# Batch norm of a graph network layer: sums taken during the expert read-back, scale and shift applied tile by tile in the next stage

**Profile.** One profiled execution on the slowest core, in us unless ns is written; L12 is line 12 of the kernel. 1 busy time (PEld: TensorE's weight loads), 2 busy tenths in 40 slices (PEclk: granted clock), 3 DMA queues, 4 the chain that ended last, 5 costly groups with the idle time before them and its releaser, 6 DMA issues. The chain is left out here.

```text
span 5980.8 us, 94889 instructions
## 1 busy us (share of the span) xinstructions
PE 4687.8 (78%) x22327; PEld 3436.0 (57%) x22327; DVE 3715.2 (62%) x11366; ACT 1919.0 (32%) x5997; POOL 3716.5 (62%) x3976
## 2 busy tenths in 40 slices
PE   3577777776499996677777767667777699999998
PEld 2554444445299995444444445444333478888887
DVE  8746666665812115555555554555555589999997
ACT  0142222222022221422222233221000477777775
POOL 0157777772066663377777746777777467777771
PEclk9999999996699998899999988999677799999998
DMA  6045555554099995355555555666555478888884
GB/s 175 16 131 147 148 147 148 147 147 91 9 352 337 334 340 140 99 148 147 148 147 147 147 105 165 200 198 199 157 157 157 75 238 260 259 259 261 259 260 102
DMA packets 694295, 1062.44 MB, mean 178 GB/s; under 512 B 212573, under 2 KB 534187, under 8 KB 693106
## 3 DMA queue, kind: packets, MB, share of 16 engines
q0 software_dynamic: 180864, 480.03, 30.7%
q1 hardware_dynamic: 506279, 565.44, 29.8%
q10 hardware_dynamic: 6700, 12.04, 0.7%
HBM read 826.26 MB, written 236.47 MB: 178 GB/s over the span
## 5 line engine op out<-in xcount | busy, mean ns | idle before, releaser
L713 POOL DMA_INDIRECT agg_msg<-table,agg_idx x2496 | 2361.7, 946 | 760.5 <-issue 664.3
L745 DVE TENSOR_TENSOR acc<-acc,bank 125x256 f32 x2496 | 1052.1, 422 | 999.0 <-PE bank L826 941.7
L826 PE MATMUL bank<-agg_msg,agg_hots 128*125 128x257 f32 (+1 forms) x3328 | 1085.9, 422 | 528.3 <-DMA agg_msg<-table,agg_idx 343.6
L826 PEld LDWEIGHTS bank<-agg_msg,agg_hots 128*125 128x125 f32 x3328 | 546.7, 194 | 1059.8 <-DVE agg_hots L733 574.6
L1707 POOL DMA_INDIRECT tp_src<-table,tp_idx x832 | 805.8, 969 | 294.9 <-issue 251.9
L1721 ACT ACTIVATE tp_hots<-tp_hot,tp_weight 128x125 f32<-128x125 f32 x2496 | 813.5, 390 | 275.6 <-PE bank L1738 239.6
L826 PE MATMUL bank<-agg_msg,acc 128*125 128x256 f32 x1664 | 656.6, 503 | 290.6 <-DMA agg_msg<-table,agg_idx 214.9
L1738 PEld LDWEIGHTS bank<-tp_msg,tp_hots 128*125 128x125 f32 x4992 | 680.7, 189 | 47.1
L1738 PE MATMUL bank<-tp_msg,tp_hots 128*125 128x128 f32 x4992 | 685.4, 274 | 0.0
L826 PEld LDWEIGHTS bank<-agg_msg,acc 128*125 128x125 f32 x1664 | 317.8, 230 | 628.2 <-DVE acc L733 431.2
L854 ACT ACTIVATE agg_made<-bank,agg_made 128x128 f32<-128x128 f32 x786 | 289.0, 368 | 1180.8 <-PE bank L809 1169.7
(11 more groups left out here) (293 smaller groups left out, 6235.1 us busy)
## 6 DMA issues: line engine op xcount, KB each, us to landing
tp_weight<-edge_rows SPq DMA_DIRECT2D x832, 130.0 KB
edge_rows<-agg_made SPq DMA_DIRECT2D x262, 390.0 KB, 3.8
acc<-in_L_w_laid_dram SPq DMA_DIRECT2D x162, 512.0 KB
acc<-in_L_gnn_w_dram SPq DMA_DIRECT2D x162, 512.0 KB
kept_hots<-acc SPq DMA_DIRECT2D x208, 252.0 KB, 2.7
tp_hot<-kept_hots SPq DMA_DIRECT2D x208, 252.0 KB
agg_msg<-table,agg_idx POOLq DMA_INDIRECT x2496, 2.8
table<-tab_out SPq DMA_DIRECT2D x40, 560.0 KB
```

The costliest lines, as they stand in the source:

```text
L713: pool.indirect_dma_start(out=msg[PER * g + r][:, 0:D], out_offset=None, in_=table[:, :], in_offset=bass.IndirectOffsetOnAxis(ap=idx[g][:, ...
L745: dve.tensor_tensor(row, row, bank[0:P, 0:D], ALU.add).then_inc(s_add, 1)
L826: pe.matmul(net.bank[w % BANKS][0:P, 0:sums], hot[w % HOTS][:, 0:P], msg[w][:, :], start=True, stop=True).then_inc(s_sum, 1)
```

**Starting point.**

| what | value |
| --- | --- |
| median of 3 runs | 5984.43 us (5983.42 to 5992.99) |
| profiled execution, whole time | 5982.46 us |
| its span in the profile | 5980.8 us |
| busy in the span: TensorE matmul, VectorE, ScalarE, GpSimd | 4687.8, 3715.2, 1919.0, 3716.5 us |
| read-back, from its first load to the next phase | 2286.0 to 2345.1 us |
| batch norm | 2345.1 to 2414.7 us |
| table stage of layer 1 | 2414.7 to 2484.7 us |

**Reference program.**

```python
y = x + core                      # core: the two experts' rows of each node, weighted by its gates
mean = jnp.mean(y, axis=0)
var = jnp.mean((y - mean) ** 2, axis=0)
out0 = (y - mean) * jax.lax.rsqrt(var + BN_EPS) * gamma + beta
...
x = x + out0                      # residual
h = jnp.maximum(_layernorm(x, axis=-1), 0.0)      # layer 1 begins
```

**Change tried.** The batch norm phase is removed; its work is spread over the two phases beside it.

In the read-back, SP now issues all loads, k = 0 and k = 1 of each group in turn, and at the end gamma and beta. TensorE averages the first tile's rows; VectorE keeps that as `center` and, after the ten adds of each group, subtracts it from the five tiles in place. ScalarE squares each centred tile into a ring of SQ = 10, and TensorE sums both the centred tile (bank 1) and its square (bank 2) over the nodes. After the last tile VectorE makes mean and variance of the centred values, ScalarE the root, and VectorE two rows that stay in SBUF: `bn_scale` = gamma / root and `bn_shift` = beta - mean x scale.

In the table stage of layer 1, `normed=True` puts three VectorE steps ahead of each tile's statistics: multiply the tile's sums by `bn_scale`, add `bn_shift` to the tile of `net.x`, add the scaled sums to it. GpSimd clears the tile's sums after that, tile by tile, in place of the one memset. The waits name VectorE's own semaphores; the leads are 16, 16 and 15.

```diff
 table_stage(..., after=None, normed=False):
+        s_shifted, s_scaled = ph.sem("shifted"), ph.sem("scaled")
...
             def _(pool):
                 if clear is not None:
                     pool.memset(clear, 0.0).then_inc(s_clear, 1)
+                if normed:
+                    for t in range(T):
+                        pool.wait_ge(s_updated, t + 1)
+                        pool.memset(node_row(acc, t), 0.0).then_inc(s_clear, 1)
...
+                def scale_sums(t):
+                    row = node_row(acc, t)
+                    dve.tensor_tensor(row, row, net.bn_scale[:, :], ALU.mult).then_inc(s_scaled, 1)
+
+                def shift(t):
+                    row = node_row(net.x, t)
+                    dve.tensor_tensor(row, row, net.bn_shift[:, :], ALU.add).then_inc(s_shifted, 1)
+
+                def add_sums(t):
+                    dve.wait_ge(s_scaled, t + 1)
+                    dve.wait_ge(s_shifted, t + 1)
+                    row = node_row(net.x, t)
+                    dve.tensor_tensor(row, row, node_row(acc, t), ALU.add).then_inc(s_updated, 1)
+
                 def measure(t):
-                    if by is not None:
+                    if by is not None or normed:
                         dve.wait_ge(s_updated, t + 1)
...
                 steps = ((14, measure), (13, gather), (11, norm))
+                if normed:
+                    steps = ((16, scale_sums), (16, shift), (15, add_sums)) + steps
...
         with net.phase("take") as ph:
-            R, wide = 4, STORE * D
+            R, wide, SQ = 4, STORE * D, 10
...
+            sq = free[:, 2 * R * wide:2 * R * wide + SQ * D].rearrange("p (t d) -> p t d", d=D)
+            center, gamma, beta, mean = (ph.sb(name, [P, D]) for name in ("center", "gamma", "beta", "mean"))
...
+            first, sums, squares = net.bank[0], net.bank[1], net.bank[2]
                 @block.sync
                 def _(sp):
                     for g in range(T // STORE):
-                        load_group(sp, g, 0)
+                        for k in (0, 1):
+                            if g >= R:
+                                sp.wait_ge(s_y[k], STORE * (g - R + 1))
+                            for of in SPREAD:
+                                sp.dma_start(got[g % R][k][of], tiles_of(outb, k * T + STORE * g)[of]).then_inc(s_got[g % R][k], 16)
+                    sp.dma_start(gamma[:, :], row_of(a["L0_gnn_gamma"])).then_inc(s_w, 16)
+                    sp.dma_start(beta[:, :], row_of(a["L0_gnn_beta"])).then_inc(s_w, 16)
                 @block.scalar
                 def _(act):
-                    for g in range(T // STORE):
-                        load_group(act, g, 1)
+                    for t in range(T):
+                        act.wait_ge(s_yc, t + 1)
+                        if t >= SQ:
+                            act.wait_ge(s_sums, t - SQ + 1)
+                        act.activation(sq[:, t % SQ, :], xm[:, t, :], ACT.Square).then_inc(s_sq, 1)
+                    act.wait_ge(s_var, 1)
+                    act.activation(net.bn_scale[:, :], net.bn_scale[:, :], ACT.Sqrt).then_inc(s_root, 1)
+                @block.tensor
+                def _(pe):
+                    pe.wait_ge(s_y[1], 1)
+                    pe.matmul(first[0:P, 0:D], net.ones[0:P, 0:P], xm[:, 0, :], start=True, stop=True).then_inc(s_first, 1)
+                    for t in range(T):
+                        pe.wait_ge(s_yc, t + 1)
+                        pe.matmul(sums[0:P, 0:D], net.ones[0:P, 0:P], xm[:, t, :], start=(t == 0), stop=(t == T - 1))
+                        pe.wait_ge(s_sq, t + 1)
+                        pe.matmul(squares[0:P, 0:D], net.ones[0:P, 0:P], sq[:, t % SQ, :], start=(t == 0),
+                                  stop=(t == T - 1)).then_inc(s_sums, 1)
                 @block.vector
...
+                        if g == 0:
+                            dve.wait_ge(s_first, 1)
+                            dve.tensor_scalar(center[:, :], first[0:P, 0:D], 1.0 / P, None, ALU.mult).then_inc(s_center, 1)
+                            dve.wait_ge(s_center, 1)
+                        for t in range(STORE * g, STORE * g + STORE):
+                            dve.wait_ge(s_y[1], t + 1)
+                            dve.tensor_tensor(xm[:, t, :], xm[:, t, :], center[:, :], ALU.subtract).then_inc(s_yc, 1)
+                    step = Chain(dve, s_step)
+                    scale, shift = net.bn_scale[:, :], net.bn_shift[:, :]
+                    dve.wait_ge(s_sums, T)
+                    step(dve.tensor_scalar(mean[:, :], sums[0:P, 0:D], 1.0 / N, None, ALU.mult))
+                    step(dve.tensor_tensor(scale, mean[:, :], mean[:, :], ALU.mult))
+                    step(dve.scalar_tensor_tensor(scale, squares[0:P, 0:D], 1.0 / N, scale, ALU.mult, ALU.subtract))
+                    dve.tensor_scalar(scale, scale, 0.0, BN_EPS, ALU.max, ALU.add).then_inc(s_var, 1)
+                    dve.wait_ge(s_root, 1)
+                    step(dve.reciprocal(scale, scale))
+                    dve.wait_ge(s_w, 32)
+                    step(dve.tensor_tensor(scale, scale, gamma[:, :], ALU.mult))
+                    step(dve.tensor_tensor(shift, mean[:, :], scale, ALU.mult))
+                    dve.tensor_tensor(shift, beta[:, :], shift, ALU.subtract)
-                @block.tensor
-                def _(pe):
-                    for t in range(T):
-                        pe.wait_ge(s_y[1], t + 1)
-                        pe.matmul(net.bank[0][0:P, 0:D], net.ones[0:P, 0:P], xm[:, t, :], start=(t == 0), stop=(t == T - 1))
-def batch_norm(net):
...
 def gnn_kernel(nc, a, out):
...
-        experts(net, tokens, outb)
-        batch_norm(net)
-        table_stage(net, "tab1", table1, whole_w(a["L1_w_neigh_t"]), relu_norm, two_products, None, clear=sums)
+        with ExitStack() as norm:
+            net.bn_scale, net.bn_shift = (norm.enter_context(nc.sbuf_tensor(name, [P, D], F32))
+                                          for name in ("bn_scale", "bn_shift"))
+            experts(net, tokens, outb)
+            table_stage(net, "tab1", table1, whole_w(a["L1_w_neigh_t"]), relu_norm, two_products, None, normed=True)
```

More of the change, by code:

```diff
@@ L930, in table_stage @@
 def table_stage(net, tag, table, load, stage, products, scale, make_w=None, by=None, keep=True, clear=None,
-                clear_sums=False, init=False, after=None):
+                clear_sums=False, init=False, after=None, normed=False):
     RING = 2 * STORE
@@ L1578, in _ @@
                                                          ALU.mult, ALU.add).then_inc(s_y[k], 1)
-                @block.tensor
-                def _(pe):
-                    for t in range(T):
-                        pe.wait_ge(s_y[1], t + 1)
-                        pe.matmul(net.bank[0][0:P, 0:D], net.ones[0:P, 0:P], xm[:, t, :], start=(t == 0), stop=(t == T - 1))
-def batch_norm(net):
-    a = net.a
-    y = net.acc_view(D)
-    sq = net.acc[:, T * D:2 * T * D].rearrange("p (t d) -> p t d", d=D)
-    PART = 10
-    parts = [slice(t, t + PART) for t in range(0, T, PART)]
-    with net.phase("bn") as ph:
-        mean, scale = ph.sb("mean", [P, D]), ph.sb("scale", [P, D])
-        gamma, beta = ph.sb("gamma", [P, D]), ph.sb("beta", [P, D])
-        s_w, s_all, s_step, s_yc, s_sq = ph.sem("w"), ph.sem("all"), ph.sem("step"), ph.sem("yc"), ph.sem("sq")
-        s_var, s_root, s_beta = ph.sem("var"), ph.sem("root"), ph.sem("beta")
-        wide = [P, PART, D]
-        with ph.block() as block:
-            @block.sync
-            def _(sp):
-                sp.dma_start(gamma[:, :], row_of(a["L0_gnn_gamma"])).then_inc(s_w, 16)
-                sp.dma_start(beta[:, :], row_of(a["L0_gnn_beta"])).then_inc(s_w, 16)
-            @block.tensor
-            def _(pe):
-                for t in range(T):
-                    if t % PART == 0:
-                        pe.wait_ge(s_sq, t // PART + 1)
-                    mm = pe.matmul(net.bank[1][0:P, 0:D], net.ones[0:P, 0:P], sq[:, t, :], start=(t == 0), stop=(t == T - 1))
-                mm.then_inc(s_all, 1)
-            @block.scalar
-            def _(act):
-                for k, part in enumerate(parts):
-                    act.wait_ge(s_yc, k + 1)
-                    act.activation(sq[:, part, :], y[:, part, :], ACT.Square).then_inc(s_sq, 1)
-                act.wait_ge(s_var, 1)
-                act.activation(scale[:, :], scale[:, :], ACT.Sqrt).then_inc(s_root, 1)
-            @block.gpsimd
-            def _(pool):
-                pool.wait_ge(s_w, 32)
-                for part in parts:
-                    pool.tensor_tensor(net.x[:, part, :], net.x[:, part, :], bc(beta[:, :], 1, wide), ALU.add).then_inc(s_beta, 1)
-            @block.vector
-            def _(dve):
-                step = Chain(dve, s_step)
-                step(dve.tensor_scalar(mean[:, :], net.bank[0][0:P, 0:D], 1.0 / N, None, ALU.mult))
-                for part in parts:
```

(13 more changed lines are left out.)

7 lines of the change are left out of this document (2 added, 5 removed).

**Forecast.** VectorE was taken to become the limit of read-back and table stage. From the profiled 5982.46 us, minus 55.2 (batch norm stage gone), plus 18.6 (longer table stage), plus 1 (cold TensorE): 5947 us, range 5935 to 5961.

**Effect.** Run time went down by 0.68%.

The changed kernel takes 5947.93 us (median of 4 runs, 5943.74 to 5952.01) against 5988.08 (5983.42 to 5992.99) for the kernel before, both on one chip: a ratio of 0.9932, 95% interval 0.9918 to 0.9946. The forecast was 5947 us.

What follows compares the result with a forecast made beforehand.

Steps and rivals of the forecast that it cites:

- the stretch: Time from SP's first read-back load to the first VectorE instruction of the aggregation behind the table stage; 198.7 us before.
- read-back group: Read-back: five subtractions of 0.34 us join ten adds, 5.75 us per group, above the DMA's 5.10.
- group of the table stage: Table stage of layer 1: VectorE needs 7.35 us per group of five tiles, against 5.90 for ScalarE and TensorE.
- last root's wait: Table stage of layer 1: 0.5 us allowed for the last root, within 74.0 us until the last group's norm.
- behind the last norm: Table stage of layer 1: ten tiles of ScalarE's and TensorE's work and the last store, 14.6 us, unchanged.
- the 1 us for a cold TensorE: Table stage's ten tail tiles: 1 us added because TensorE's granted clock may fall after idling 1.5 us per group.
- the price of the instruction: Each of 200 added VectorE tensor_tensor of 125x256 costs 0.34 us start to start, bounds 0.275 and 0.404.
- The drain rule: Rival for VectorE's added instructions: no overlap between them, 16 us more, 5963 us; chance 0.06.
- the lock: Rival in the table stage: each GpSimd memset holds up a VectorE product, 57 us over 50 tiles, 6004 us; chance 0.03.
- A wait for the root: Table stage sign: VectorE's wait for ScalarE's root should vanish; the prediction is wrong if VectorE still waits for it.
- slow-queue rival: Read-back: SP's queue alone moves half of what two do, 98 us for 12.8 MB, 5988 us; chance 0.03.
- the forecast's own case: Whole kernel: the main case, 5939 to 5953 us, from 0.03 us either way on 200 instructions; chance 0.60.

**Why the prediction was right.**

That the median of 5947.93 lies within 1 us of the forecast is partly luck. The four runs spread over 8 us, the medians differ by 40.2 us where the forecast took 35.6 off the profiled execution, and a later measurement of the same kernel gave 5964.41. What the prediction can be held to is the stretch: 163.1 us predicted, 164.3 measured.

On the clock of the first load (2286.0 before, 2287.74 after) the steps compare so:

| step of the prediction | predicted | measured |
| --- | --- | --- |
| first add after the first load | 6.0 | 5.62 |
| read-back group | 5.75 | 5.64 |
| last sum after the first load | 67.7 | 66.7 |
| tail with the boundary | 5.8 | 5.6 |
| table stage starts | 73.5 | 72.3 |
| group of the table stage | 7.35 | 7.29 |
| last root's wait | 0.5 | 4.22 |
| behind the last norm | 14.6 | 14.6 |
| table stage, with the 1 us for a cold TensorE | 89.6 | 92.0 |
| whole stretch | 163.1 | 164.3 |

**Right: the price of the instruction.** 0.34 us was taken from a 64x256 row and a wide one; the starts lie 0.335 apart in both stages. The 150 in the table stage are thus sized to 1 us. The drain rule of the Trainium skill's page "VectorE: DVE Perf Modes" was a rival here; rows of 0.42 whose starts lie 0.335 apart speak against it. The prediction quoted only half of that section, which also says that a next instruction that is not held starts earlier. In the model of the same page of the Trainium skill, section "Two Vector instructions with no wait between them", an instruction whose inputs and output begin in the same quarters of the partitions as those before is not held, and in this kernel's code all of these begin at the first partition; so read as a whole, the page agrees with the trace. The Trainium skill's page "Vector Engine (DVE) Microarchitecture Reference", section "Measured stream behaviour on trn2", gives 1.0417 ns per column and about 75 ns per instruction. An estimate from it is 0.34 and 1.41 us for 256 and 1280 columns: this case shows 0.335 and 1.40.

**Right: the change of limits.** VectorE takes over in both stages; the runs without the shift and without the centre show it by what comes next, 5.90 of ScalarE and TensorE and some 5.3 of the DMA. One queue is enough under VectorE's limit, as the run with two shows. GpSimd's memsets cost nothing visible, and the lock, which the prediction gave 0.03 for memsets, is real for GpSimd instructions that read.

**Off, and in part cancelling.** The read-back ended 1 us earlier than predicted: its group counted the 0.08 us by which the last add's reading overlaps the next instruction, and 0.34 for 0.335. A wait of 0.74 us for the second block of rows, which the prediction left out, took some of that back.

The table stage was 2.4 us longer, and the step that failed is "0.5 for the last root", which measured 4.22. The last group's tensor_tensor work ends with its statistics at 2432.8, and by the trace ScalarE could have made the root then (no run moved it). But ScalarE issues it in its fixed order, behind the five tiles of the group before, which it could only start at that group's norm (2431.36). So the last group comes 5.9 us behind, at ScalarE's pace: fifteen tiles, not ten, hang behind the last norm that VectorE sets. A wait for the root was among the prediction's own signs of being wrong, and it came out at this one group. The trace of the kernel before has the same end (VectorE's timeline):

```profile
2469.76 0.19 DVE L1073 RECIPROCAL rstd<-rstd 125x5 f32<-125x5 f32 x1 [4.58 <-ACT rstd L999]
```

The 1 us for a cold TensorE was not needed. The granted clock is 0.50 (1.2 GHz) until 2384, where VectorE sets the pace all the same, 0.99 from there to the last norm, with TensorE busy for 43.5 of those 53 us, and 0.94 in the tail, which took 14.60 us as before. In the read-back the last squares ran at 1.00 (2350.0 to 2354.5).

**Slips in the sums.** The slow-queue rival's 98 us follows from no row: at half of the 217 GB/s of the earlier trace rows its 12.8 MB take 118 us, and the kernel would take 6008 us and be slower. And 0.03 us on 200 instructions is 6 us, so the forecast's own case begins at 5941 and not 5939. Neither moves the forecast.

**Right, but not taken apart.** The prediction read the subtractions' 6.06 us as the price of GpSimd's additions. That is so, but the run without beta shows that taking them off alone gives 8.5 us in that stage, and 6.4 of the stretch in that execution. The prediction didn't need the split, because it took the whole stage away.

**What to carry to other kernels.**

A pass that is spread over another stage is worth that stage's slack, and not the pass. Read the slack by group, because busy time promises too much: VectorE's 23.4 of 70 us left 46.6, the 150 instructions need 50.3, and yet the stage grew by 22.0 us. Its first norm came 12.83 us after its start where it had come after 3.10 (2417.82 - 2414.72), while ScalarE and TensorE had next to nothing to do, and each group behind it took 7.29 in place of 5.90. Look at the end of the stage too: groups that pass through engines in a fixed order end at the pace of the later engine, so more tiles than one lead hang behind the last step of the limiting one. Where VectorE with many small instructions is the limit, join them first, and keep GpSimd instructions that read SBUF away from its two-input ones.

**What the runs showed of the hardware.**

- A tensor_tensor of VectorE with both inputs in SBUF and a GpSimd instruction that reads SBUF exclude each other, in both directions. VectorE's held rows read 0.61 and 0.95 in place of 0.41 us and end 0.27 to 0.28 after GpSimd's has ended, the time of their own 256 columns; GpSimd's addition reads 0.98 in place of 0.72 when it is the one held. Beside a memset of GpSimd (0.42 for a product, 0.45 in the earlier trace rows), or with statistics of one input beside a copy (0.41), nothing is lost. Even the 125x5 product of the norm read 0.55 instead of 0.17 beside GpSimd's addition.
- The reciprocal of 125x256 takes 1.75 us with no GpSimd work beside it, and took the same beside GpSimd's additions in the kernel before: that is its own price, four times that of a product.
- A second issuing queue brought the read-back nothing that stands out of the scatter: under VectorE's limit its groups take 5.64 us with one queue and with two, under the DMA's 5.29 with one and 5.10, 5.28 and 5.37 with two.
